# An 8-bit integer write as quantiser in a decoder layer's feed-forward stage, and its residual add on VectorE

## The edit

In both phases the value times the inverse scale is written straight into an 8-bit integer tile, and a second operation copies that tile to bfloat16 for TensorE. The number added and subtracted and the clamps are gone. In the first phase both operations are VectorE's, so that GpSimd and ScalarE have no part in them; block 0 is quantised ahead of four small scale operations. In the second phase ScalarE writes the integers, and ScalarE (two tiles) and VectorE (four) copy them. TensorE waits for these two copies instead of the clamp. The residual of blocks 0 to 6 is added by VectorE directly after its scaling; GpSimd does nothing in the second phase. The float32 buffers that were shared by both phases are now separate.

```diff
+        x8 = [sb(f"x8_{s}", [P, CC, HALF], I8) for s in range(2)]
+        h8 = [sb(f"h8_{s}", [P, FT, HALF], I8) for s in range(2)]
...
         def _(pool):
-                nc.gpsimd.tensor_scalar(xr[n % 2][:], block_input(n), small[:, XINV], MAGIC, ALU.mult,
-                                        ALU.add).then_inc(x_rounded, 1)
...
-            for n in range(NB - 1):
-                pool.wait_ge(resid_in[n % 2], 16 * (n // 2 + 1))
-                pool.wait_ge(o_scaled, n + 1)
-                nc.gpsimd.tensor_tensor(o_sb[n % 2][:], o_sb[n % 2][:], resid[n % 2][:], ALU.add).then_inc(o_done, 1)
...
         def _(act):
-            nc.scalar.activation(xr[0][:], block_input(0), ACT.Identity, scale=small[:, XINV],
-                                 bias=magic[:, 0:1]).then_inc(x_first, 1)
...
-                nc.scalar.activation(hr[n % 2], hidden[:, n, :, :], ACT.Identity, scale=small[:, HINV],
-                                     bias=magic[:, 0:1]).then_inc(h_rounded, 1)
+                nc.scalar.activation(h8[n % 2][:], hidden[:, n, :, :], ACT.Copy, scale=small[:, HINV]).then_inc(h_rounded, 1)
...
-                nc.scalar.activation(hq[n % 2][:, 0:BACK, :], hr[n % 2][:, 0:BACK, :], ACT.Identity,
-                                     bias=magic[:, 1:2]).then_inc(hq_act, 1)
+                nc.scalar.copy(hq[n % 2][:, 0:BACK, :], h8[n % 2][:, 0:BACK, :]).then_inc(hq_act, 1)
...
         def _(pe):
-                pe.wait_ge(hq_done, n)
+                pe.wait_ge(hq_act, n)
+                pe.wait_ge(hq_dve, n)
...
         def _(dve):
+            def cut_x(n):
...
+                nc.vector.tensor_scalar(x8[n % 2][:], block_input(n), small[:, XINV], None, ALU.mult).then_inc(x_rounded, 1)
+                dve.wait_ge(x_rounded, n + 1)
...
+                nc.vector.tensor_copy(xq[n % 3][:], x8[n % 2][:]).then_inc(xq_done, 1)
+
+            cut_x(0)
...
-                nc.vector.tensor_scalar(xq[n % 3][:], xr[n % 2][:], -MAGIC, QMAX, ALU.add, ALU.min).then_inc(x_cut, 1)
-                dve.wait_ge(x_cut, n + 1)
-                nc.vector.tensor_scalar(xq[n % 3][:], xq[n % 3][:], -QMAX - 1.0, None, ALU.max).then_inc(xq_done, 1)
...
-                nc.vector.tensor_scalar(here[:, BACK:FT, :], hr[n % 2][:, BACK:FT, :], -MAGIC, None, ALU.add).then_inc(hq_dve, 1)
-                dve.wait_ge(hq_dve, n)
-                dve.wait_ge(hq_act, n)
-                nc.vector.tensor_scalar(here[:], here[:], QMAX, -QMAX - 1.0, ALU.min, ALU.max).then_inc(hq_done, 1)
+                nc.vector.tensor_copy(hq[n % 2][:, BACK:FT, :], h8[n % 2][:, BACK:FT, :]).then_inc(hq_dve, 1)
...
                 nc.vector.tensor_tensor(o_sb[n % 2][:], m.psum[:, 2 * (n % 4):2 * (n % 4) + 2, :].rearrange(
                     "p a (t c) -> p (a t) c", c=C), dscale[:, :].unsqueeze(1).to_broadcast([P, 4, C]), ALU.mult).then_inc(o_scaled, 1)
+                dve.wait_ge(resid_in[n % 2], 16 * (n // 2 + 1))
+                dve.wait_ge(o_scaled, n + 1)
+                nc.vector.tensor_tensor(o_sb[n % 2][:], o_sb[n % 2][:], resid[n % 2][:], ALU.add).then_inc(o_done, 1)
```

More of the change, by code:

```diff
@@ L11 @@
 I32 = mybir.dt.int32
+I8 = mybir.dt.int8
 RMAX = bass.bass_isa.ReduceOp.max
@@ L1109, in feed_forward @@
         hidden = sb("hidden", [P, NB, FT, HALF])
[L1111 to L1114, removed]
+        xf = [sb(f"xf{s}", [P, CC, HALF]) for s in range(DEEP)]
+        x8 = [sb(f"x8_{s}", [P, CC, HALF], I8) for s in range(2)]
+        h8 = [sb(f"h8_{s}", [P, FT, HALF], I8) for s in range(2)]
         xq = [sb(f"xq{s}", [P, CC, HALF], BF16) for s in range(3)]
@@ L1121, in feed_forward @@
         dscale = sb("dscale2", [P, C])
-        magic = sb("magic", [P, 2])
         hq = [sb(f"hq{s}", [P, FT, HALF], BF16) for s in range(2)]
@@ L1129, in feed_forward @@
         BOTH_EXPC, BOTH_SIG = slice(0, 2), slice(2, 4)
-        prep, clip_exp = sem("prep"), sem("clip_exp")
+        clip_exp = sem("clip_exp")
         row_full, row_max, spread = sem("row_full"), sem("row_max"), sem("spread")
-        x_known, x_scaled, h_scaled = sem("x_known"), sem("x_scaled"), sem("h_scaled")
+        x_scaled, h_scaled = sem("x_scaled"), sem("h_scaled")
         xf_in = [sem(f"xf_in{s}") for s in range(DEEP)]
-        x_first, x_rounded, x_cut, xq_done = sem("x_first"), sem("x_rounded"), sem("x_cut"), sem("xq_done")
+        x_rounded, xq_done = sem("x_rounded"), sem("xq_done")
         gu_full, silu_done = sem("gu_full"), sem("silu_done")
         mine_done, theirs_done, h_maxed = sem("mine_done"), sem("theirs_done"), sem("h_maxed")
-        h_rounded, hq_act, hq_dve, hq_done = sem("h_rounded"), sem("hq_act"), sem("hq_dve"), sem("hq_done")
+        h_rounded, hq_act, hq_dve = sem("h_rounded"), sem("hq_act"), sem("hq_dve")
         down_done, o_scaled, o_done = sem("down_done"), sem("o_scaled"), sem("o_done")
-        first_rounded, first_back, first_done = sem("first_rounded"), sem("first_back"), sem("first_done")
+        first_rounded, first_done = sem("first_rounded"), sem("first_done")
         last_down, last_scaled, last_done = sem("last_down"), sem("last_scaled"), sem("last_done")
@@ L1146, in block_input @@
         def block_input(n):
-            return m.xnT[:, :, HALF * n:HALF * n + HALF] if n < 2 else xf[n % DEEP]
+            return m.xnT[:, :, HALF * n:HALF * n + HALF] if n < 2 else xf[n % DEEP][:]
         HALVES = (slice(0, FT // 2), slice(FT // 2, FT))
@@ L1156, in _ @@
                 if n >= 2 + DEEP:
-                    sp.wait_ge(x_rounded, n - DEEP)
-                sp.dma_start(xf[n % DEEP], m.normT_hbm[BLOCKS[n]]).then_inc(xf_in[n % DEEP], 16)
+                    sp.wait_ge(x_rounded, n - DEEP + 1)
+                sp.dma_start(xf[n % DEEP][:], m.normT_hbm[BLOCKS[n]]).then_inc(xf_in[n % DEEP], 16)
             for n in range(2):
@@ L1174, in _ @@
         def _(pool):
[L1175 to L1182, removed]
-                nc.gpsimd.tensor_scalar(xr[n % 2][:], block_input(n), small[:, XINV], MAGIC, ALU.mult,
-                                        ALU.add).then_inc(x_rounded, 1)
-            pool.wait_ge(x_known, 1)
-            for n in range(1, 3):
-                round_x(n)
             for n in range(NB):
-                if n + 3 < NB:
-                    round_x(n + 3)
                 for i in range(MINE, FT):
@@ L1202, in _ @@
             nc.scalar.activation(small[:, BOTH_EXPC], m.clips[:], ACT.Exp, scale=-1.0).then_inc(clip_exp, 1)
-            act.wait_ge(prep, 2)
-            act.wait_ge(x_known, 1)
-            nc.scalar.activation(xr[0][:], block_input(0), ACT.Identity, scale=small[:, XINV],
-                                 bias=magic[:, 0:1]).then_inc(x_first, 1)
             act.wait_ge(x_scaled, 1)
@@ L1222, in _ @@
             for half in HALVES:
-                nc.scalar.activation(hr[0][:, half, :], hidden[:, 0, half, :], ACT.Identity, scale=small[:, HINV],
-                                     bias=magic[:, 0:1]).then_inc(first_rounded, 1)
+                nc.scalar.activation(h8[0][:, half, :], hidden[:, 0, half, :], ACT.Copy,
+                                     scale=small[:, HINV]).then_inc(first_rounded, 1)
             for n in range(1, NB):
                 if n == 2:
-                    act.wait_ge(first_back, 2)
+                    act.wait_ge(first_done, 2)
                 if n > 2:
                     act.wait_ge(hq_dve, n - 2)
-                nc.scalar.activation(hr[n % 2], hidden[:, n, :, :], ACT.Identity, scale=small[:, HINV],
-                                     bias=magic[:, 0:1]).then_inc(h_rounded, 1)
+                nc.scalar.activation(h8[n % 2][:], hidden[:, n, :, :], ACT.Copy, scale=small[:, HINV]).then_inc(h_rounded, 1)
                 act.wait_ge(h_rounded, n)
@@ L1288, in _ @@
             pe.wait_ge(o_scaled, NB - 4)
-            pe.wait_ge(hq_done, NB - 1)
+            pe.wait_ge(hq_act, NB - 1)
+            pe.wait_ge(hq_dve, NB - 1)
             for k in range(2):
@@ L1320, in _ @@
             link(nc.vector.tensor_tensor(small[:, XSC], m.psum[:, 1, 0:1], small[:, 2:3], ALU.mult))
-            nc.vector.reciprocal(small[:, XINV], small[:, XSC]).then_inc(x_known, 1)
+            link(nc.vector.reciprocal(small[:, XINV], small[:, XSC]))
+            def cut_x(n):
+                if n >= 2:
+                    dve.wait_ge(xf_in[n % DEEP], 16 * len([k for k in range(2, n + 1) if k % DEEP == n % DEEP]))
+                    dve.wait_ge(xq_done, n - 1)
+                nc.vector.tensor_scalar(x8[n % 2][:], block_input(n), small[:, XINV], None, ALU.mult).then_inc(x_rounded, 1)
+                dve.wait_ge(x_rounded, n + 1)
+                if n >= 3:
+                    dve.wait_ge(gu_full, FT * (n - 2))
+                nc.vector.tensor_copy(xq[n % 3][:], x8[n % 2][:]).then_inc(xq_done, 1)
+            cut_x(0)
             for rows, i0, i1 in ((P, 0, FT - 1), (FR, FT - 1, FT)):
@@ L1353, in largest @@
                                              apply_absolute_value=True))
```

(9 more changed lines are left out.)

## The computation

```python
def fake_quant(x, clip):                       # one scale for the whole tensor
    scale = sigmoid(clip) * max(abs(x)) / 127
    return clip_to(round(x / scale), -128, 127) * scale
xq = fake_quant(layernorm(x), clip_x)
gate, up = xq @ q(w_gate).T, xq @ q(w_up).T    # 704 hidden channels
h  = fake_quant(silu(gate) * up, clip_down)    # needs the maximum over all of h
x  = x + h @ q(w_down).T
```

## The kernel as it stood

| what | value |
|---|---|
| measured time, median of 3 runs | 1037.65 us (1035.65 to 1039.76) |
| profiled execution | 1038.55 us, span 1036.7 us |
| granted TensorE clock, mean of the span | 0.941 |
| busy share: TensorE, VectorE, ScalarE, GpSimd | 86%, 70%, 58%, 33% |
| 923 to 985 us (first phase): VectorE busy in each 9 us from 931 us | 8.07, 8.89, 8.90, 8.93, 8.93, 8.83 us |
| 1001 to 1028 us (second phase): VectorE busy in each 9 us | 8.93, 8.97, 8.93 us |
| the same stretches of the second phase: ScalarE busy | 8.60, 7.34, 1.15 us |
| the same stretches: TensorE busy, granted clock | 7.14, 4.99, 5.82 us; 0.84, 0.92, 0.88 |

### Profiler output for the unedited kernel

One profiled execution on the slowest core, in us unless ns is written; L12 is line 12 of the kernel. 1 busy time (PEld: TensorE's weight loads), 2 busy tenths in 40 slices (PEclk: granted clock), 3 DMA queues, 4 the chain that ended last, 5 costly groups with the idle time before them and its releaser, 6 DMA issues. The chain is left out here.

```text
span 1036.7 us, 16926 instructions
## 1 busy us (share of the span) xinstructions
PE 893.9 (86%) x5859; PEld 440.0 (42%) x5863; DVE 726.5 (70%) x1432; ACT 605.7 (58%) x1115; POOL 337.1 (33%) x360
## 2 busy tenths in 40 slices
PE   4889999998999898998998999999997558847655
PEld 2433444463446243643452436434344434523243
DVE  3889777758667939686769286877725774179987
ACT  2335777645685774466757654677875125337792
POOL 1331544224410175043201642234112321027534
PEclk9989999999999999999999999999999767769978
DMA  4321214611221412012214111122005112031026
GB/s 156 109 83 35 86 63 81 90 41 62 78 74 43 143 56 72 29 48 86 84 41 158 46 55 39 45 78 86 27 20 173 30 62 63 8 135 61 1 82 202
DMA packets 79998, 76.01 MB, mean 73 GB/s; under 512 B 19260, under 2 KB 74172, under 8 KB 79916
## 3 DMA queue, kind: packets, MB, share of 16 engines
q1 hardware_dynamic: 74908, 71.41, 22.4%
q10 hardware_dynamic: 3456, 2.94, 0.9%
q0 software_dynamic: 1552, 0.58, 0.6%
HBM read 22.43 MB, written 13.13 MB: 34 GB/s over the span
## 5 line engine op out<-in xcount | busy, mean ns | idle before, releaser
L688 ACT ACTIVATE probs<-psum 128x512 f32<-128x512 f32 (+1 forms) x608 | 314.4, 578 | 183.5 <-PE psum L878 180.1
L1052 DVE CUSTOM_DVE_ANT_0 junk<-psum,mask 128x640 bf16<-128x640 f32 (+3 forms) x256 | 252.6, 1022 | 52.0 <-PE psum L843 50.5
L608 POOL TENSOR_SCALAR_AFFINE_SELECT probs<-probs 128x512 f32<-128x512 f32 x128 | 82.2, 644 | 412.7 <-ACT probs L688 412.6
L878 PE MATMUL psum<-q_stack,k_stack 98*128 98x512 bf16 (+3 forms) x768 | 187.1, 331 | 7.1 <-ACT probs L688 3.8
L903 PE MATMUL psum<-probs,v_sb 128*17 128x512 f32 (+3 forms) x1536 | 160.2, 494 | 5.0 <-POOL probs L608 4.9
L1048 DVE TENSOR_REDUCE rowmax<-psum 128x4 f32<-128x512 f32 (+2 forms) x96 | 97.6, 1044 | 65.4 <-PE psum L837 64.7
L843 PE MATMUL psum<-k_stack,q_stack 96*128 96x512 bf16 (+3 forms) x512 | 128.6, 346 | 8.7 <-DVE rowmax L1052 5.7
L878 PEld LDWEIGHTS psum<-q_stack,k_stack 98*128 98x128 bf16 x768 | 62.2, 97 | 136.1 <-ACT probs L688 84.7
L803 PE MATMUL psum<-xnT,wT 128*128 128x512 f32 x192 | 93.7, 624 | 0.3
L730 PE MATMUL psum<-wT,xnT 128*128 128x256 f32 x384 | 87.3, 386 | 0.0
L656 ACT ACTIVATE xnT<-psum 128x512 f32<-128x512 f32 x80 | 44.2, 597 | 61.9 <-PE psum L791 55.1
(11 more groups left out here) (167 smaller groups left out, 1231.6 us busy)
## 6 DMA issues: line engine op xcount, KB each, us to landing
q_stack<-q_parts SPq DMA_DIRECT2D x192, 64.0 KB, 2.6
k_stack<-k_parts SPq DMA_DIRECT2D x192, 64.0 KB, 2.6
xq_stack<-xq_parts SPq DMA_DIRECT2D x192, 64.0 KB, 2.6
xn<-in_x SPq DMA_DIRECT2D x8, 512.0 KB, 6.7
res<-in_x SPq DMA_DIRECT2D x4, 1024.0 KB, 6.5
resid_hbm<-res SPq DMA_DIRECT2D x8, 512.0 KB, 2.6
resid<-resid_hbm SPq DMA_DIRECT2D x8, 512.0 KB, 4.4
out<-o_sb SPq DMA_DIRECT2D x7, 512.0 KB, 3.2
```

The lines of the kernel that those rows point to most:

```text
L608: nc.gpsimd.affine_select(out=tile, in_=tile, compare_op=ALU.is_ge, fill=0.0, base=0, pattern=[[0, GH], [1, P]], channel_multiplier=-1).th ...
L688: nc.scalar.activation(probs[n % 2][:, heads * k:heads * k + heads, 0:cols], bank_a(s)[:, 0:heads * cols].rearrange("p (h n) -> p h n", h= ...
L878: last = nc.tensor.matmul(bank[:, cols * n:cols * n + cols], k_stack[:, slot, h, P * j:P * j + P], q_stack[:, slot, half, h, q0 - HALF * h ...
L1052: nc.vector.tensor_tensor_reduce(out=junk[D_STEPS.place(s) % 2][:, 0:keys], in0=bank_d(s)[:, 0:keys], in1=m.mask[:, T - keys:T], scale=1.0 ...
```

## Forecast, written ahead of the run

VectorE was taken to set the pace in both phases, with ScalarE the next limit in the second. The sum was 1037.65 - 8.5 (second phase) - 1 (first phase) = 1028 us, range 1024 to 1032.5.

## Measured

The kernel now needs 1.2% less time.

The changed kernel takes 1024.32 us (median of 4 runs, 1021.9 to 1027.85) against 1037.0 us: ratio 0.9877, 95% interval 0.9841 to 0.9913. The profiled execution took 1024.34 us with a span of 1022.6 us, 14.1 us less than the one before. Of these, 11.0 us lie in the feed-forward part and 3.1 us in the attention part, which the change does not touch. The table cuts each trace at the two VectorE reciprocals that give the inverse scales (start to start), and at the end of the last residual add.

A forecast was written before the change was run, and what follows sets the result against it.

The forecast's parts named there:

- the price of the clamp: Second phase: VectorE's 5.28 us block was scaling 1.21, subtraction 1.21 and clamp 2.98 us; the clamp goes.
- the prediction's sum for VectorE: Second phase: integer copy 1.2 us and residual add 1.2 us beside the scaling, some 3.7 us per block.
- a copy from 8-bit integers: Second phase, VectorE: copying 2048 integers to bfloat16 costs about what subtraction of the same elements cost, 1.2 us.
- The term that was mis-sized: Second phase: a gain of 8 to 9.5 us, with ScalarE as the next limit.
- the ends that the prediction itself names: End of the second phase: 1024 to 1025.5 us, where the kernel before ended at 1034.1 us.
- ScalarE's block: Second phase: 2.94 + 1.15 = 4.09 us if integer writes are no slower; seven blocks end near 1018.7 us.
- TensorE never became the limit: Second phase, alternative limit: if TensorE's 4.5 us blocks set the pace, the end is 1026.5 us.
- A step that failed: End of second phase: the 4.29 us last residual load, which waited for GpSimd's late sum, leaves the end.
- From ScalarE's last copy to the end of the last add: End of second phase: after the rounding, the last down product, scaling and add need 5 to 6 us more.
- The first phase: Input quantising: write and copy cost VectorE about the same; 1 us gained, between 2 lost and 3 gained.
- The other side: Both phases: integers slow VectorE and ScalarE (6 us per block), first phase loses 2 us, about 1040 us; slower: 0.03.

## Review

### Why the prediction was right, and where its parts were off

**The main cause.** In the second phase of the kernel before, VectorE paced a block of 512 tokens at 5.28 us; after the change ScalarE paces it at 3.84 us. That phase went from 47.4 to 36.8 us, 10.6 of the 12.7 us measured. Two parts of the change share it about evenly. With the residual add alone moved from GpSimd to VectorE the phase was 42.6 us and the kernel took 0.995 times the time before (0.9921 to 0.9979); with the integers alone and the add left on GpSimd it was 41.7 us and 0.9926 (0.99 to 0.9953); with both 36.8 us and 0.9877 (0.9841 to 0.9913). The savings of 4.8 and 5.7 us add up to 10.6. The phases are from one trace each; in another run of the changed second phase it took 38.6 us, so the shares are rough.

**The place of the add.** The prediction counted the clamp's 2.98 us as the price of the clamp, which the integers save. Two of the three microseconds were a wait for GpSimd. Its add of the residual ran from 1007.45 to 1010.65 us, the clamp that started at 1008.47 us beside it ended 0.81 us after the add; without an add on GpSimd the clamp of the same 3072 elements took 0.96 us in each of seven blocks. So VectorE gained from taking over an operation of 1.23 us. That the prediction's sum for VectorE came out all the same, 3.7 us a block, is in part luck: the change took away the clamp and its neighbour at once. The Trainium skill states the rule on the page "SBUF — State Buffer", section "Who interferes with whom": a VectorE instruction in a two-port mode and a GpSimd instruction share a port pair, and "Whoever issues first gets the shared pair for the whole instruction; the other fully blocks (not throttle)." The trace agrees in both orders, though it does not show modes or ports: the clamp that came second was held, 2.98 against 0.96 us, and where VectorE's subtraction came first, it kept its 1.21 us and the add took 3.20 instead of 2.34 us.

**The integers.** That a copy from 8-bit integers would cost VectorE what the float32 subtraction of 2048 elements had cost, 1.2 us, was right: 1.23 us. The page "VectorE: DVE Perf Modes" of the Trainium skill (section "Mode 2×_2P — use both read ports for one tensor") describes a mode of two results a cycle for one source in SBUF that packs no bits and so works for float32 too. The equal times for float32 and int8 sources fit it; the trace does not show which mode ran. With the clamp's undisturbed 0.96 us gone, VectorE's block is 3.68 us, and ScalarE's becomes the longer one.

**The term that was mis-sized.** The second phase was to gain 8 to 9.5 us and gained 10.6; by the ends that the prediction itself names, 1024 to 1025.5 us against 1034.1, it would have been 8.6 to 10.1. ScalarE's block was put at 2.94 + 1.15 = 4.09 us; writing integers took 2.85 and copying them 1.05, with a small overlap, 3.84 us together. Seven blocks at 0.25 us less are 1.8 us. TensorE never became the limit: its down product of a block took 2.88 us in the steady part of the changed kernel, at a granted clock of 1.00, which is 2.4 GHz, from 990 to 1016 us. Before, four of the eight blocks took 4.3 to 4.7 us and the others 2.9, and the mean granted clock of the phase was 0.82, against 0.91 after.

**A step that failed.** The prediction took the load of the last residual off the end. It is still there: it starts after the add of block 5, takes 4.62 us, and VectorE waits 1.32 us for it. From ScalarE's last copy to the end of the last add the prediction allowed 5 to 6 us; it took 6.7, and 5.3 in a run with a third residual buffer, in which the wait vanished and the phase was 35.4 us.

**The first phase.** Predicted was a gain of 1 us, and the traces give 1.0 to 1.4: 63.3 us in three traces with integers, 64.6 and 64.7 in two without, and 63.7 in the trace of the kernel before. In that last one TensorE's granted clock was 0.64 in the first 8 us of the phase, in the five others 0.50, which is the level of 1.2 GHz. VectorE's quantising shrank from 16.0 to 13.5 us, but the operations did not become cheaper: the shortest subtraction and clamp took 0.67 and 0.43 us, the shortest integer write and copy 0.75 and 0.69. What shrank is the time above that. GpSimd's additions for the rounding ran beside these operations before and are gone after; that it was they that held VectorE, as in the second phase, no run shows.

**The other side.** The prediction's strongest way to a slower kernel needed integers that make ScalarE slower, 6 us per block. ScalarE's block was 3.84 us; where its two operations of the kernel before ran without a wait, they repeated every 4.02 us.

**What is left.** The prediction's 1028 us stood for 9.5 us gained; 12.7 were measured, and 1024.32 us lies only just inside its range of 1024 to 1032.5. The two phases explain 11.0 us in the pair of traces, or 12.0 with the first phase compared at the same clock. The rest is not shown to belong to the change: the attention part, whose code is the same, reached the inverse input scale at 917.7 to 929.0 us in six traces.

### What to carry to other kernels

Before an operation's duration is used as its price, compare its shortest and its longest instance: 0.96 and 2.98 us for one clamp meant a neighbour, not work, and moving the neighbour's work onto the "busy" engine was worth 4.8 us here, the integers, which do away with the clamp, 5.7. Where two buffers are refilled by a load that waits for their reader, add reader, issue and load and compare half of that with the block: 4.26 us with the slow reader was above ScalarE's 3.84, and with the fast one the load still set the end.

### What the runs showed of the hardware

- GpSimd's add of two tiles in SBUF and VectorE's one-input operations from SBUF to SBUF did not slow each other evenly: a VectorE operation that started first kept its time (1.21 us) and the add beside it was longer (3.20 against 2.34 us); a clamp that started second was longer by nearly what was left of the add (2.98 against 0.96 us, with 2.18 us of the add left).
- Writing int8 from float32 cost no more than writing float32 on ScalarE (2.85 against 2.94 us for 3072 elements; the latter also added a bias), and int8 to bfloat16 on VectorE as much as float32 to bfloat16 (1.23 against 1.21 us for 2048).
- The load of the last residual block, 512 KB, took 4.29 to 5.92 us in five kernels; between two runs of the same second phase, 4.62 against 5.92 us, it alone moved the end by 1.3 us.
